# Plain fp32 products in a 30-step layernorm loop, and row statistics over two interleaved tiles

## The diff under test

The loop's products take the transposed tile and the weights as plain fp32: 8 products per slot in place of 24, and no remainder, on any engine. The transposed tile is copied once, without rounding. The four statistics instructions of a unit become two, each reading two tiles with their elements alternating, so that the even and odd parts of one instruction's output are the figures of one tile each; the aggregation is gone, and the sum of squares goes straight to the row factor (eps and the weights carry the factors 256 and 16 in its place).

```diff
-            def multiply(m0, m, tiles):
-                ...
-                parts = [(g, w, c) for c in range(CB) for g, w in ((g_hi, w_hi), (g_hi, w_lo), (g_lo, w_hi))]
-                for t in tiles:
-                    for n, (g, w, c) in enumerate(parts):
-                        last = nc.tensor.matmul(ps[...], g[:, r, c, t * P:(t + 1) * P], w[:, c], ...)
...
-                    freed(pe, f_lo, m0 + m - 1)
-                    freed(pe, f_lc, m0 + m - 1)
+                    freed(pe, f_gt, m0 + m - 1)
                     for c in range(CB):
                         for t in range(UT):
-                            last = nc.tensor.matmul(ps[...], state[...], ident[:], start=(t == 0), stop=True,
-                                                    is_transpose=True, skip_group_check=True)
+                            last = nc.tensor.transpose(ps[...], state[...], ident[:])
                 if live(4):
-                    multiply(m0, j - 4, range(UT // 2))
-                if live(2):
-                    ...
-                    for c in range(CB):
-                        last = nc.tensor.matmul(ps[:, q + c, own:UT * P], neg_ident[:],
-                                                g_hi[:, r, c, own:UT * P], start=False, stop=True, ...)
-                if live(4):
-                    multiply(m0, j - 4, range(UT // 2, UT)).then_inc(f_mm, 1)
+                    ...
+                    for t in range(UT):
+                        for c in range(CB):
+                            last = nc.tensor.matmul(ps[:, q + t // 2, t % 2 * C:(t % 2 + 1) * C],
+                                                    g_t[:, r, c, t * P:(t + 1) * P], w_c[:, c], start=(c == 0),
+                                                    stop=(c == CB - 1))
+                    last.then_inc(f_mm, 1)
...
-                    nc.scalar.activation(g_hi[:, r], ps[:, q:q + 2], ACT.Copy).then_inc(f_hi, 1)
+                    nc.scalar.activation(g_t[:, r], ps[:, q:q + 2], ACT.Copy).then_inc(f_gt, 1)
...
-                if live(3):
-                    ...
-                    nc.scalar.activation(g_lo[:, r, :, own:UT * P], ps[:, q:q + 2, own:UT * P],
-                                         ACT.Copy).then_inc(f_lc, 1)
...
-            def rest(m0, m):
-                ...
-                V.tensor_tensor(g_lo[:, r, :, 0:own], ps[:, q:q + 2, 0:own], g_hi[:, r, :, 0:own].bitcast(F32),
-                                ALU.subtract).then_inc(f_lo, 1)
...
-                for t in range(UT):
-                    last = V.bn_stats(st[:, u, t], state[:, u, t * C:(t + 1) * C])
+                for t in range(0, UT, 2):
+                    last = V.bn_stats(st[:, u, t:t + 2].rearrange("p a b -> p (a b)"),
+                                      state[:, u, t * C:(t + 2) * C].rearrange("p (t c) -> p c t", t=2))
                 last.then_inc(f_bn, 1)
-            def aggregate(m0, m):
-                ...
-                for t in range(UT):
-                    last = V.bn_aggr(mv[:, u, t], st[:, u, t])
-                last.then_inc(f_mv, 1)
...
-                    pool.wait_ge(f_mv, n + 1)
-                    nc.gpsimd.tensor_tensor(ve[:, u], mv[:, u, :, 1], eps_t[:, 0:UT], ALU.add).then_inc(f_ve, 1)
+                    pool.wait_ge(f_bn, n + 1)
+                    nc.gpsimd.tensor_tensor(ve[:, u], st[:, u, :, 2], eps_sum[:, 0:UT], ALU.add).then_inc(f_ve, 1)
```

More of the change, by code:

```diff
@@ L21 @@
 GAIN = 100.0
+ROOT = 16.0
 MASKED = -1e30
@@ L36 @@
 SLOTS = BATCHES * STEPS * UNITS
-SETUP_STEPS = 4 + 5 + 4 * CB + 4
-def vector_tiles(m):
-    return 1 + m % 2
+SETUP_STEPS = 3 + 3 + 4 * CB + 4
 def freed(eng, sem, count):
@@ L80, in build @@
         ident = sb("ident", [P, P])
-        neg_ident = sb("neg_ident", [P, P], F32R)
         avg = sb("avg", [P, P])
@@ L84, in build @@
         eps_t = sb("eps_t", [P, 8])
+        eps_sum = sb("eps_sum", [P, 8])
         gain_t = sb("gain_t", [P, 8])
@@ L97, in build @@
         w_c = sb("w_c", [P, CB, C])
-        w_hi = sb("w_hi", [P, CB, C], F32R)
-        w_lo = sb("w_lo", [P, CB, C], F32R)
         lnw = sb("lnw", [P, CB])
@@ L133, in build @@
         x1_sb = sb("x1_sb", [P, 2, UNITS, UF])
-        st = sb("st", [P, UNITS, UT, 6])
-        mv = sb("mv", [P, UNITS, UT, 2])
+        st = sb("st", [P, UNITS, UT, 3])
         ve = sb("ve", [P, UNITS, UT])
@@ L150, in build @@
         GR = 4
-        g_hi = sb("g_hi", [P, GR, CB, UT * P], F32R)
-        g_lo = sb("g_lo", [P, GR, CB, UT * P], F32R)
+        g_t = sb("g_t", [P, GR, CB, UT * P])
         ps = ctx.enter_context(nc.psum_tensor("ps", [P, 8, 512], F32))
@@ L211, in build @@
         f_bn = sem("f_bn")
-        f_mv = sem("f_meanvar")
         f_ve = sem("f_ve")
         f_rs = sem("f_rstd")
-        f_lo = sem("g_lo_ready")
         f_z = sem("state_ready")
@@ L220, in build @@
         f_tp = sem("g_transposed")
-        f_hi = sem("g_hi_ready")
-        f_sub = sem("g_hi_subtracted")
-        f_lc = sem("g_lo_copied")
+        f_gt = sem("g_t_copied")
         f_mm = sem("product_done")
@@ L309, in _ @@
             nc.gpsimd.memset(avg[:], 1.0 / C).then_inc(s_id, 1)
-            pool.wait_ge(s_id, 11)
+            nc.gpsimd.memset(eps_sum[:], EPS * C).then_inc(s_id, 1)
+            pool.wait_ge(s_id, 12)
             def slot(k, j, live):
@@ L382, in _ @@
         def _(pe):
-            pe.wait_ge(s_id, 11)
+            pe.wait_ge(s_id, 12)
             pe.wait_ge(s_in, 7 * 16)
@@ L389, in _ @@
             last.then_inc(s_wt, 1)
-            pe.wait_ge(s_set, 4)
+            pe.wait_ge(s_set, 3)
             for k in range(CB):
@@ L496, in slot @@
                     pe.wait_ge(f_g, m0 + m + 1)
-                    freed(pe, f_lo, m0 + m - 1)
-                    freed(pe, f_lc, m0 + m - 1)
+                    freed(pe, f_gt, m0 + m - 1)
                     for c in range(CB):
                         for t in range(UT):
[L502 to L505, removed]
+                            last = nc.tensor.transpose(ps[:, q + c, t * P:(t + 1) * P],
+                                                       state[:, m % UNITS, t * C + c * P:t * C + (c + 1) * P],
+                                                       ident[:])
@@ L506, in slot @@
                     last.then_inc(f_tp, 1)
                 if live(4):
-                    multiply(m0, j - 4, range(UT // 2))
-                if live(2):
-                    m = j - 2
-                    q, r, own = (m % 2) * 2, m % GR, vector_tiles(m) * P
-                    pe.wait_ge(f_hi, m0 + m + 1)
-                    for c in range(CB):
-                        last = nc.tensor.matmul(ps[:, q + c, own:UT * P], neg_ident[:],
-                                                g_hi[:, r, c, own:UT * P], start=False, stop=True,
-                                                skip_group_check=True)
-                    last.then_inc(f_sub, 1)
@@ L519, in slot @@
-                if live(4):
-                    multiply(m0, j - 4, range(UT // 2, UT)).then_inc(f_mm, 1)
+                    m = j - 4
+                    q, r = 4 + (m % 2) * 2, m % GR
+                    pe.wait_ge(f_gt, m0 + m + 1)
+                    if not (isinstance(m0, int) and m0 + m < 2):
+                        pe.wait_ge(f_z, m0 + UNITS + m - 1)
+                    for t in range(UT):
[3 more added lines that the diff above has]
+                                                    stop=(c == CB - 1))
@@ L594, in slot @@
                                          scale=1.0 / GAIN).then_inc(f_g, 1)
-                if live(3):
-                    m = j - 3
-                    q, r, own = (m % 2) * 2, m % GR, vector_tiles(m) * P
-                    act.wait_ge(f_sub, m0 + m + 1)
-                    nc.scalar.activation(g_lo[:, r, :, own:UT * P], ps[:, q:q + 2, own:UT * P],
-                                         ACT.Copy).then_inc(f_lc, 1)
                 if live(0):
@@ L626, in _ @@
             for k in range(CB):
-                last = V.tensor_scalar(w_s[:, k], w_t[:, k], lnw[:, k:k + 1], GAIN, ALU.mult, ALU.mult)
+                last = V.tensor_scalar(w_s[:, k], w_t[:, k], lnw[:, k:k + 1], GAIN * ROOT, ALU.mult, ALU.mult)
             step(last)
-            dve.wait_ge(s_id, 11)
-            step(V.tensor_scalar(neg_ident[:], ident[:], -1.0, None, ALU.mult))
+            dve.wait_ge(s_id, 12)
             for k in range(CB):
@@ L636, in _ @@
                 last = V.tensor_tensor(w_c[:, k], w_s[:, k], ps[:, 1, 0:C], ALU.subtract)
[L637 to L641, removed]
+            step(last)
             dve.wait_ge(s_cv, 1)
@@ L779, in normalise @@
                 last.then_inc(f_z, 1)
-            def rest(m0, m):
-                q, r, own = (m % 2) * 2, m % GR, vector_tiles(m) * P
-                dve.wait_ge(f_lc, m0 + m + 1)
-                freed(dve, f_mm, m0 + m - GR + 1)
-                V.tensor_tensor(g_lo[:, r, :, 0:own], ps[:, q:q + 2, 0:own], g_hi[:, r, :, 0:own].bitcast(F32),
```

(16 more changed lines are left out.)

## What the kernel has to compute

```python
# x: (64, 256, 256) fp32, adj: (256, 256) int32
x = x + gnn(layernorm(x), adj, gnn_W, gnn_a)     # graph attention, 4 heads of 64, elu
def step(h):
    h = h + 0.01 * tanh(h)
    h = h * sigmoid(h)
    h = layernorm(h, ln_w, ln_b)                  # over the 256 channels, eps 1e-5
    return h @ W + b                              # 256 x 256
h = layernorm(x)
for _ in range(30):
    h = step(h)
out = x + h
```

## The kernel as it stood

| | us |
|---|---|
| median of 3 runs (range) | 4780.85 (4779.73 to 4783.64) |
| span of the profiled execution | 4777.8 |
| busy TensorE / VectorE / ScalarE / GpSimd | 4574.0 / 4440.7 / 3932.2 / 3975.2 |
| L485 products, three kinds, x7680 each | 2236.3, 2154.9, 2154.0 (291, 281, 280 ns each, overlapping) |
| L376 GpSimd sum, x960 | 2320.6 (2417 ns each) |
| L368, L370 GpSimd eps and power, x960 each | 195.1, 978.1 (203, 1019 ns each) |
| L786 VectorE remainder, x960 | 517.4 (539 ns each) |
| L802 VectorE aggregation, x3840 | 353.7 (153 ns each, four in 0.37 us on the timeline) |
| L589, L593, L606 ScalarE round, silu, tanh, x960 each | 987.3, 1008.2, 1016.1 (1028, 1050, 1058 ns each) |
| L600 ScalarE copy of the remainder, x960 | 668.0 (696 ns each) |
| L840 VectorE output sum | 3210 ns each |

### One profiled run, no edit

The page is one execution under the profiler, slowest core; times in us unless marked ns, Lnnn a source line. Parts: engine busy times, 40 slices in busy tenths (PEclk is TensorE's granted clock), DMA queues, the critical chain, the costliest instruction groups (busy, mean ns, idle before and its releaser), DMA issues.

```text
span 4777.8 us, 115787 instructions
## 1 busy us (share of the span) xinstructions
PE 4574.0 (96%) x37260; PEld 4485.9 (94%) x37260; DVE 4440.7 (93%) x15224; ACT 3932.2 (82%) x5378; POOL 3975.2 (83%) x3663
## 2 busy tenths in 40 slices
PE   7889997999999989999999989999999899999998
PEld 6778886999999989999999989999999799999998
DVE  8999998999999999999999999999999999999999
ACT  5777776888888868888888868888888688888886
POOL 4767666988898878988898868998989688899886
PEclk9998997999999999999999999999999899999999
DMA  2222223000000001000000010000000000000000
GB/s 59 69 70 68 67 67 104 0 0 0 0 0 0 0 26 44 0 0 0 0 0 0 4 66 0 0 0 0 0 0 0 35 0 0 0 0 0 0 0 35
DMA packets 87706, 85.54 MB, mean 18 GB/s; under 512 B 4720, under 2 KB 87536, under 8 KB 87664
## 3 DMA queue, kind: packets, MB, share of 16 engines
q1 hardware_dynamic: 87664, 85.08, 5.7%
HBM read 51.51 MB, written 33.55 MB: 18 GB/s over the span
## 4 chain that ended last, share of the span: by engine, by line
PE 83%; DVE 11%; issue 5%; DVEq 0%; ACT 0%; POOL 0%; DMA 0%; SPq 0%; ACTq 0%; POOLq 0%
PE ps L485 56%; PE ps L502 18%; PE ps L515 6%; DVE x_sb L671 3%; DVE nmx L696 1%; PE ps L432 1%; DVE x_sb L840 1%; DVE x_st L732 1%; PE ps L467 1%; DVE g_st L741 1%; DVE mxl L691 1%; DVE state L811 1%; DVE hn L716 0%; DVE state L777 0%; DVE x_sb L693 0%
## 5 line engine op out<-in xcount | busy, mean ns | idle before, releaser
L376 POOL TENSOR_TENSOR state<-state,th 128x1024 f32<-128x1024 f32 x960 | 2320.6, 2417 | 9.6 <-ACT th L606 9.6
L485 PE MATMUL ps<-w_hi,g_hi 128*128 128x256 f32 x7680 | 2236.3, 291 | 1.4 <-DVE g_lo L786 1.4
L485 PE MATMUL ps<-w_lo,g_hi 128*128 128x256 f32 x7680 | 2154.9, 281 | 0.0
L485 PE MATMUL ps<-w_hi,g_lo 128*128 128x256 f32 x7680 | 2154.0, 280 | 0.0
L811 DVE SCALAR_TENSOR_TENSOR state<-ps,rstd,c_bc 128x256 f32<-128x256 f32 x3840 | 1591.2, 476 | 282.7 <-PE ps L485 282.7
L589 ACT ACTIVATE g_hi<-ps 128x1024 fp32r<-128x1024 f32 x960 | 987.3, 1028 | 583.0 <-PE ps L502 582.9
L485 PEld LDWEIGHTS ps<-w_lo,g_hi 128*128 128x128 f32 x7680 | 1456.4, 190 | 0.0
L485 PEld LDWEIGHTS ps<-w_hi,g_hi 128*128 128x128 f32 x7680 | 1453.1, 189 | 1.8 <-DVE g_lo L786 1.8
L485 PEld LDWEIGHTS ps<-w_hi,g_lo 128*128 128x128 f32 x7680 | 1449.1, 189 | 0.0
L794 DVE BATCH_NORM_STATS2 st<-state 128x6 f32<-128x256 f32 x3840 | 1339.3, 411 | 0.0
L502 PE MATMUL ps<-ident,state 128*128 128x128 f32 x7680 | 1007.2, 275 | 105.0 <-issue 65.6
(11 more groups left out here) (81 smaller groups left out, 3335.4 us busy)
## 6 DMA issues: line engine op xcount, KB each, us to landing
xin<-in_x SPq DMA_DIRECT2D x64, 256.0 KB, 2.8
xres<-in_x SPq DMA_DIRECT2D x64, 256.0 KB, 2.7
x_scratch<-xres SPq DMA_DIRECT2D x64, 256.0 KB, 2.2
x_sb<-x_scratch SPq DMA_DIRECT2D x32, 512.0 KB, 8.8
out<-x_sb SPq DMA_DIRECT2D x32, 512.0 KB, 2.9
gw<-in_L_gnn_W SPq DMA_DIRECT2D x1, 256.0 KB, 2.8
a_bc<-in_L_gnn_a SPq DMA_DIRECT2D x1, 256.0 KB, 4.4
adj_i<-in_adj SPq DMA_DIRECT2D x1, 256.0 KB, 4.6
```

Source lines behind the costliest of these rows:

```text
L376: nc.gpsimd.tensor_tensor(state[:, u], state[:, u], th[:, j % TR], ALU.add).then_inc(f_u, 1)
L485: last = nc.tensor.matmul(ps[:, q + t // 2, t % 2 * C:(t % 2 + 1) * C], g[:, r, c, t * P:(t + 1) * P], w[:, c], start=(n == 0), stop=(n == ...
```

## Expected

GpSimd was to bound the loop at some 3.85 us a slot: 960 x 0.19 = 182 us, plus 27 us at batch ends, gave 4781 - 209, about 4572 us, taken as 4580 us for lost rhythm; range 4500 to 4700 us.

## Timing with the edit

Run time went up by 5.2%.

The changed kernel takes 5031.15 us (median of 4 runs, 5030.19 to 5031.97) against 4780.29 us for the kernel before in the same comparison: ratio 1.0524, 95% interval 1.051 to 1.0539. It is slower by 251 us. The forecast was 4580 us.

What follows compares the result with a forecast made beforehand.

Steps and rivals of the forecast that it cites:

- The step that failed: In each loop slot, TensorE needs about 2.9 us for the transposes (1.03 us) and 8 plain fp32 products.
- who set the pace before: In the loop before the change, TensorE (always busy) and VectorE (93% busy) both set the pace, 4.04 us a slot.
- the statistics: Way to slower: loop statistics reading 1 KB apart at half speed, 2.5 us instead of 1.3, kernel about 4930 us.
- the ends of batches: In 32 slots at the ends of batches, VectorE's whole relief of about 1.0 us counts, 27 us more.
- GpSimd as the next bound: In the loop, untouched GpSimd becomes the bound: 3.79 us a slot, some 3.85 with loop overhead, giving 182 us.
- the clock: In the loop, TensorE pauses about 1 us per slot and the clock may fall; at half, over 5 us a slot.

## Review

### Why the prediction was wrong

**The main cause.** The forecast was 4580 us and 5031 us were measured. The kernel became slower because TensorE needs longer in each of the 960 slots of the loop: 16 fp32 passes of 0.216 us and 8 transposes of 0.109 us, 4.33 us, in place of 24 rounded products of 0.118 us, the transposes and a subtraction, 4.01 us, both at a granted clock of 1.00. A plain fp32 product runs as two matmul instructions (15360 in the profile for 7680 calls), and each takes nearly twice as long as a rounded one for the same 256 columns. So one plain product costs 0.432 us, 3.7 times a rounded one, and it replaces only three. With the statistics of before put back and the products alone changed, the kernel took 5055.87 us, 273 us over before; with the products rounded once instead of plain, and nothing else of the program moved, it took 4361.35 us (that kernel leaves out the remainders of both operands).

The Trainium skill, "FP8 and Floating Point Precision", section "TensorE Precision Notes", states of true fp32 "4 passes through PE array". The traces come near that factor: 0.432 us for 256 columns against 0.118 us for the rounded form, 3.7 times, and they show two instructions of nearly twice the length and not four.

**The step that failed.** "The change leaves the transposes, 1.03 us, and 8 plain fp32 products ... So TensorE needs about 2.9 us." The price was taken from a row with eight matmuls of 264 columns in 1.95 us, read as eight products. They were the eight instructions of four products: the attention stage calls this product four times per graph, 256 times for 64 graphs, and the trace of the kernel before counts 512 matmuls of that line (count, then shortest, median and longest duration in ns):

```profile
L467 PE MATMUL ps<-gw,hnt x512: 386/386/807, 26.0 to 729.5; 128*128 128x264 f32 x171
```

Read per call, the row of eight in 1.95 us gives (1.95 - 0.39) / 7 = 0.223 us per instruction and 0.446 us per product. Eight such products of 256 columns would have been 16 x 0.216 = 3.46 us, with the transposes 4.33 us, and 0.32 us a slot over 960 slots would have forecast a slower kernel. The median duration of 386 ns was no warning: it is one instruction's.

**A smaller slip: who set the pace before.** The prediction said that TensorE and VectorE both set the pace of 4.04 us, as VectorE was busy 93% of the time. TensorE alone set it, at 4.01 us, between the ends of batches: VectorE waited for it there, and with VectorE relieved by the new statistics alone the slot shortened by 0.01 us.

**Right: the statistics.** The prediction took 1.3 us for them at best and feared that reading elements 1 KB apart would run at half speed. They take 1.30 us, less than the 1.40 us of the four plain reads. With the statistics alone changed the kernel took 4755.18 us, 28 us less than before. Between the ends of batches VectorE's relief became a wait for TensorE: there the slot shortened by 0.2% (5947 against 5933 matmuls in the same 700 us), 9 us in all; the ends of batches gave 21 us.

**Right in kind: the ends of batches.** The prediction gave VectorE's relief there in full, about 1.0 us in each of 32 slots. The distance between the output sums of two units went from 8.3 us on the mean to 7.4 us, and the ends of batches together became 39 us shorter.

**Not reached in the outcome, and mis-sized: GpSimd as the next bound.** The prediction set GpSimd's slot at 3.79 us, and at 3.85 us with an overhead of the loop, because no idle time was marked between its two sums; the sum after those started 4.21 us later, with 0.52 us of marked waiting. With TensorE relieved (products rounded once, or half of their columns left out) GpSimd did become the pace, but at 3.60 us with nothing on top. In the timeline of the kernel before, the eps addition on GpSimd waited a little for the aggregation without a mark:

```profile
2701.02 0.37 DVE L802 BATCH_NORM_AGGREGATE mv<-st 128x2 f32<-128x6 f32 x4
...
2701.47 0.20 POOL L368 TENSOR_TENSOR ve<-mv,eps_t 128x4 f32<-128x4 f32 x1
```

The sum before it ended at 2701.36, the aggregation at 2701.39, the addition started at 2701.47. In the kernel with half the columns, where nothing makes it wait, it starts before the modelled end of the sum:

```profile
2700.56 2.37 POOL L365 TENSOR_TENSOR state<-state,th 128x1024 f32<-128x1024 f32 x1
...
2702.88 0.20 POOL L357 TENSOR_TENSOR ve<-st,eps_sum 128x4 f32<-128x4 f32 x1
```

That is 0.16 us, and the sum itself is 0.04 us shorter (2.41 to 2.37): together the missing 0.19 us. The mean over the slots from 1000 to 1600 us says the same: the addition started 0.32 us after the end of the sum in the kernel before and 0.05 us ahead of it with half the columns, 0.37 us of waiting in each slot, and 4.01 less 0.37 and 0.04 is 3.60 us. No run removed this wait alone.

**Of no weight: the clock.** The prediction allowed for a falling clock once TensorE pauses. In the changed kernel it does not pause between the ends of batches. At the end of the first batch, where it waits for VectorE, the granted clock was 0.94 from 1800 to 1880 us, against 0.89 from 1740 to 1820 us in the kernel before. In the kernel with products rounded once TensorE was idle about 1.6 us in each slot, and between the ends of batches the granted clock stayed at full; at the end of the first batch it was 0.72 from 1640 to 1720 us, where VectorE was busy 98% of the time (stretch between the ends of batches: length, busy us and count by engine, granted clock):

```profile
4000.00:4300.00 300.00, 168.53 (x1329) 151.97 (x1330) 239.78 (x500) 252.15 (x251) 293.49 (x251) 1.00 0.00 0
```

### What to carry to other kernels

Before an operation is priced from rows of another stage, divide the profile's count by the number of calls in the source: a plain fp32 product of 256 columns appears as two matmuls of 0.216 us, and the row's count is of instructions, not of products. Three rounded products (0.353 us) are then cheaper on TensorE than one plain one (0.432 us), also with the subtraction that the remainder needs (0.24 or 0.34 us for the 8 products of a slot), and what the plain form takes off the other engines brings nothing while TensorE is full. Interleaving two tiles in one statistics read costs no time here and makes the aggregation unnecessary (28 us with the products of before, 25 us with the plain ones), so that part is worth keeping.

### What was not expected of the hardware

A plain fp32 matmul instruction of 128 columns starts 0.111 us after the one before it and one of 256 columns 0.216 us, each with a weight load of its own that the profile shows at 191 to 195 ns. With 128 columns the loads are longer than the distance between two starts: they overlap one another in the profile (16 in 1.86 us) and do not set the distance. An fp32 transpose of 128 columns is a single instruction of 0.109 us, so transposes do not show the double count. A strided statistics read (elements 1 KB apart) of 512 elements takes 0.65 us, as fast per element as a plain one or faster (0.35 us for 256).
